# Four more channels kept on the chip and stored, in place of an accumulating DMA

**Trace summary.** How to read it: one execution, slowest core, us unless ns; L and a number is a source line. 1 busy time by engine, 2 the same in 40 slices (tenths; PEclk the granted TensorE clock), 3 DMA queues, 4 the chain that set the end, 5 groups by cost and what they waited for, 6 DMA issues and landing times.

```text
span 71.8 us, 1333 instructions; the slowest of 8 cores (70.0 to 71.8 us)
## 1 busy us (share of the span) xinstructions
PE 59.2 (82%) x418; PEld 56.5 (79%) x418; DVE 50.1 (70%) x114; ACT 43.0 (60%) x112; POOL 36.9 (51%) x65
## 2 busy tenths in 40 slices
PE   4999699139996999999998999999999999990000
PEld 4999499039994999999996988789999999980000
DVE  2962278494288579998899999334899998978000
ACT  3990536900891999999999440031699996590000
POOL 6900110399740999999899853000000798359100
PEclk9999999975899999999999999999999999999995
DMA  0799999999999899999859799989992389997992
GB/s 5 240 220 235 260 302 343 304 346 333 320 330 319 291 348 372 340 305 336 291 156 219 147 256 176 194 215 146 214 322 98 17 112 111 147 156 135 156 258 78
DMA packets 7766, 16.42 MB, mean 229 GB/s; under 512 B 848, under 2 KB 3408, under 8 KB 7760
## 3 DMA queue, kind: packets, MB, share of 16 engines
q1 hardware_dynamic: 6752, 14.71, 71.6%
q0 software_dynamic: 864, 1.57, 17.2%
q10 hardware_dynamic: 144, 0.07, 0.5%
HBM read 13.13 MB, written 3.67 MB: 234 GB/s over the span
## 4 chain that ended last, share of the span: by engine, by line
PE 53%; DMA 13%; DVE 12%; POOL 3%; SPq 3%; issue 3%; ACT 2%; POOLq 2%; DVEq 0%; ACTq 0%
PE ps L1264 43%; DMA bands<-bands_dram 13%; DVE bn L824 5%; PE ps L1139 5%; SPq L432 3%; DVE bands L941 3%; DVE stage L1043 2%; ACT stage L553 2%; POOLq L182 2%; POOL stage L807 1%; POOL scale L655 1%; DVE xn L866 1%; PE ps L1093 1%; PE ps L1106 1%; PE ps L1085 1%
## 5 line engine op out<-in xcount | busy, mean ns | idle before, releaser
L1264 PE MATMUL ps<-bands,xT 128*128 128x192 f32 (+1 forms) x256 | 42.4, 314 | 2.6 <-DMA bands<-bands_dram 2.6
L1264 PEld LDWEIGHTS ps<-bands,xT 128*128 128x128 f32 x256 | 38.0, 195 | 3.1 <-DVE xT L417 2.8
L824 DVE BATCH_NORM_STATS2 bn<-stage 128x6 f32<-128x512 f32 x24 | 15.4, 682 | 1.9 <-DMA stage<-x_rows_dram 1.9
L799 POOL DMA_DIRECT2D out_dram<-stage x6 | 5.4, 900 | 14.7 <-DVE stage L1043 14.1
L1139 PE MATMUL ps<-pack_b_sb,xn 128*128 128x128 f32 x54 | 7.9, 273 | 0.7 <-DVE xn L866 0.7
L541 ACT COPY y_own<-ps 128x384 f32<-128x384 f32 x12 | 5.6, 472 | 4.6 <-PE ps L1264 4.6
L655 POOL TENSOR_TENSOR scale<-var_eps,minus_half 128x1 f32<-128x1 f32 (+3 forms) x4 | 4.1, 1024 | 6.9 <-DVE var_eps L855 6.9
L417 ACT COPY xT<-ps 128x512 f32<-128x512 f32 (+2 forms) x12 | 5.9, 496 | 2.5 <-PE ps L1139 2.4
L1139 PEld LDWEIGHTS ps<-pack_b_sb,xn 128*128 128x128 f32 x54 | 6.3, 140 | 1.0 <-DVE xn L866 1.0
L1273 PE MATMUL ps<-ones_sb 128*128 128x128 f32 x36 | 6.1, 349 | 1.0 <-POOL ones_sb L645 1.0
L1273 PEld LDWEIGHTS ps<-ones_sb 128*128 128x128 f32 x36 | 5.9, 262 | 1.0 <-POOL ones_sb L645 1.0
(11 more groups left out here) (96 smaller groups left out, 72.4 us busy)
## 6 DMA issues: line engine op xcount, KB each, us to landing
stage<-x_rows_dram SPq DMA_DIRECT2D x12, 512.0 KB, 14.7
out_dram<-x_tiles_dram SPq DMA_DIRECT2D x2, 768.0 KB, 10.5
bands<-bands_dram SPq DMA_DIRECT2D x8, 140.0 KB, 10.2
stage<-x_rows_dram SPq DMA_DIRECT2D x4, 256.0 KB, 11.0
stage<-x_rows_dram SPq DMA_DIRECT2D x1, 1024.0 KB, 10.8
out_dram<-stage POOLq DMA_DIRECT2D x4, 256.0 KB, 5.6
bands<-bands_dram SPq DMA_DIRECT2D x8, 110.0 KB, 10.9
xT<-xT SPq DMA_DIRECT2D x2, 288.0 KB, 7.0
```

Of the source, the lines that this page charges most:

```text
L799: nc.gpsimd.dma_start(t["out"][:, first:first + n, :], mix[:, first:first + n, :], accum_op=ALU.add).then_inc(accumulated, 16)
L824: last = nc.vector.bn_stats(bn6[:, q, j, half, :], x_slot(q)[:, j, half * 512:half * 512 + 512])
L1264: ins = nc.tensor.matmul(pairs[:, :, places, :], xT[:, c, parity, m * BC:m * BC + P], rhs, start=(n == 0), stop=(n == 3))
```

**Timings so far.**

| | before |
|---|---|
| median of 3 runs | 74.57 us |
| the profiled execution | 73.55 us |
| span of the slowest core in it | 71.8 us |
| spans of the 8 cores | 70.0 to 71.8 us |
| busy PE, DVE, ACT, POOL | 59.2, 50.1, 43.0, 36.9 us |
| DMA moved, mean rate | 16.42 MB, 229 GB/s |
| accumulating DMA (software queue) | 1.57 MB, 17.2% of the 16 engines' span |
| plain DMA (hardware queue) | 14.71 MB, 71.6% |

**Computes.**

```python
v = group_norm(x, G=32)                       # x: (32, 128, 32, 32) f32
x3 = dwconv(v, w3, b3, 1); x5 = dwconv(v, w5, b5, 2); x7 = dwconv(v, w7, b7, 3)
g = mean(pointwise(concat(x3, x5, x7)), over pixels)
weights = softmax(mish(g @ w_a1.T + b_a1) @ w_a2.T + b_a2)     # 3 per image
out = x + weights[:, 0] * x3 + weights[:, 1] * x5 + weights[:, 2] * x7
```

**Patch.** Channels 24-27 join the kept units: their x is loaded (12 kept tiles instead of 8), VectorE adds onto it, GpSimd adds `mix`, and SyncE stores it. Their accumulating DMA is gone and `out` is filled with x for 20 channels, in two parts of 10, instead of 24. ScalarE makes `mix` of channels 0-1 ahead of channels 24-27, of 2-3 behind them, and of 28-29 last. GpSimd finishes channels 0-3, then 24-27, then 28-29; the stores go in the order 0-3, 24-27, 30-31, 28-29.

```diff
-WEIGH_ORDER = (1, 2, 3, 4, 5, 6, 7, 8, 0)
-FROM_X = (0, 8)
+WEIGH_ORDER = (1, 2, 3, 4, 5, 6, 7, 0, 8)
 WHOLE = 9
-DMA_ADDED = ((1, 2), (3,), (4,), (5,), (6,), (7,))
-STORED_ORDER = (8, 9, 0)
-X_KEPT_AT = {0: 0, 8: 4, 9: 6}
+DMA_ADDED = ((1, 2), (3,), (4,), (5,), (6,))
+STORED_ORDER = (0, 7, 9, 8)
+X_KEPT_AT = {0: 0, 7: 4, 8: 8, 9: 10}
+KEPT = 12
-FILLED = (slice(4, 16), slice(16, 28))
+FILLED = (slice(4, 14), slice(14, 24))
...
-        x_kept = stage[:, 1, 0, :].rearrange("p (c x) -> p c x", x=P)
+        x_kept = stage[:, 1, 0:2, :].rearrange("p j x -> p (j x)").rearrange("p (c x) -> p c x", x=P)
...
-            sp.dma_start(x_kept[:, KEPT_FROM:, :], t["x_tiles"][:, OC - KEPT_FROM:OC, :]).then_inc(x_kept_in, 16)
+            sp.dma_start(x_kept[:, KEPT_FROM:KEPT, :], t["x_tiles"][:, OC - KEPT + KEPT_FROM:OC, :]).then_inc(x_kept_in, 16)
...
-            def weigh(u):
+            def weigh(u, done=0, stop=None):
...
-                for c in range(first, first + n):
+                for c in range(first, first + n)[done:stop]:
...
-                last.then_inc(weighed, 1)
+                if stop is None:
+                    last.then_inc(weighed, 1)
...
             for u in WEIGH_ORDER:
-                weigh(u)
+                if u == 7:
+                    weigh(0, 0, 2)
+                weigh(u, 2 if u == 0 else 0)
...
+            add_threes(0)
+            add_threes(7)
             add_threes(8)
-            add_threes(0)
```

**Predicted.** Vector engines and DMA engines, still carrying accumulating transfers, were taken to finish nearly together at the end. 1.1 us of DMA work saved less about 0.2 us of later additions gave 0.9 us off 74.57: 73.7 us, range 72.7 to 74.9.

**Outcome.** Faster: a run takes 1.0% less time than it did.

The changed kernel took 73.53 us at the median (72.7 to 75.56, 17 runs) where the kernel before took 74.57 us (73.62 to 77.8, 17 runs). The ratio is 0.9898, with a 95% interval from 0.9862 to 0.9933: 1.0%, or about 0.8 us of the 74.57 us, is gone, and an unchanged time lies outside the interval.

The account below looks back on a forecast made before the run.

Parts of the forecast that it names:

- the sum: At the kernel's end: 1.1 us of DMA work saved, less about 0.2 us of later additions, making 0.9 us.
- The price of 256 KB accumulated: DMA engines, 62 to 72 us: the accumulating transfer taken away was said to cost about 1.8 us.
- The price of 256 KB stored: DMA engines, 62 to 72 us: the plain store added was said to cost 0.75 us.
- The engines' path: Vector engines at the end: VectorE still ends at 66.3 us, GpSimd near 66.4 us, last store issued at nearly the same time.
- later additions: Additions on the engines near the kernel's end come later, taking about 0.2 us off the gain.
- transfer balance: DMA engines at the end: 1.8 us accumulated against 0.75 us stored, about 1.1 us less.
- the first reason: Last store at the end: being half as large was one of two reasons for landing in 3.5 to 4 us, not 4.6.
- The time to landing: Kernel before, last store: 4.6 us from its issue's end at 67.2 us to landing, closing the 71.8 us span.
- The way to the other side: GpSimd's three additions each stretch half a us, last store issued 1.5 us later: 76.1 us; chance of slower 0.05.

Follow-up runs that it names:

- the second execution of the new order alone: Kernel before with only the new order of weighing, adding and storing, channels 24-27 still accumulated, timed again: 74.92 us against 75.44 us, ratio 0.9987.

**Why the prediction came close.**

The main cause of the measured gain is the accumulating DMA of channels 24-27 that is gone. In the kernel before, the DMA engines were still carrying accumulating transfers when the last stores were issued, and the stores ended behind them. Taking that one transfer out of the kernel before, with nothing in its place, brought the time to 0.9789 of it (0.9667 to 0.9910) and the last accumulating landing from 5.18 to 3.36 us after TensorE's end, in the mean of the eight cores. The plain store that does the work in the change gives part of this back: the last store lands 1.97 us behind the last accumulating transfer instead of 1.25 us. The balance is 0.96 us at the last landing and 0.92 us at the end of the span; by the ratio of 0.9898 the runs saw 0.8 us, with an interval from 0.5 to 1.0 us.

The predicted time was 73.7 us, 0.9 us less than before; the measured one was 73.53 us. The mechanism was right, and that the sum came so close is in part luck, since two small errors in it cancel. Point by point, in means of the eight cores unless said otherwise:

- The price of 256 KB accumulated was put at 1.8 us of all DMA engines, from the software queue's 1.00 MB in 7.1 us. Measured: 1.82 us (5.18 to 3.36) with the transfer left out, 1.68 us in the change. Right.
- The price of 256 KB stored was put at 0.75 us. Measured: 0.72 us (1.25 to 1.97). Right: the added store's full share of the engines shows in the gap behind the accumulating transfers.
- The engines' path was to stay as it was, with 0.2 us taken off the gain for later additions. That term was mis-sized: it measured near nothing. VectorE ended 1.78 us after TensorE in both kernels, GpSimd's last addition ended sooner and not later (1.64 us after TensorE instead of 2.07 us), and the last store's issue began 2.30 us after it instead of 2.20 us, by 0.9 us later on one core and not at all on the other seven. Without the term the sum would have been 1.1 us, where the traces gave 0.96 us. So a transfer balance 0.14 us too large met a deduction of 0.2 us that wasn't there.
- The last store was to land in 3.5 to 4 us instead of 4.6, for two reasons: it "is half as large and finds less traffic ahead". Measured from its issue it landed in 3.56 us instead of 4.59. The step that failed is the first reason. With the new order alone the last store also has 128 KB, and it took 4.44 us; with the old order and channels 24-27 kept it has 256 KB, and it took 3.79 us. So its size was worth about 0.2 us of the 1.0 us, and the accumulating transfer ahead of it 0.8 to 0.9 us. And even those 0.2 us were no gain in the kernel's time: with the new order alone the last landing came 6.83 us after TensorE's end, where it had come at 6.79 us, and the time was 0.9987 of before (0.9928 to 1.0047). What counts is when the accumulating queue is done and how much is stored in all, not which store is last.
- The time to landing was read from the wrong end: 4.6 us were added to the end of the last store's issue (67.2 us) to reach the span's 71.8 us, but they run from the start of that issue, at 66.7 us. The last landing came at 71.4 us, and the rest of the span lies behind it. The forecast doesn't hang on this.
- The way to the other side, GpSimd's three additions stretched by half a us each, did not happen. The three took 3.48 us on the profiled core, where two had taken 2.15 us, so the third cost 1.33 us, close to the 1.2 us that the prediction gave it.

The page of the profile alone would have told less: the slowest cores' spans are 71.8 and 71.6 us. The slowest core after the change had a granted clock of 0.936 for the whole span against 0.962, and that clock was lower before 30 us and full behind.

**What to carry to other kernels.**

When the last transfers are plain stores beside accumulating ones, ask which queue holds the DMA engines and price both kinds by their bytes and the time of their packets in that very stretch: here 256 KB cost 1.8 us accumulated and 0.7 us stored. Putting a store in place of an accumulating transfer pays only the difference, and reordering the stores behind it paid nothing here. Where the TensorE clock differs between executions, measure the tail from TensorE's last matmul on every core, not from the span of the slowest one.

**What the runs showed of the hardware.**

The gap from the last accumulating landing to the last store's landing is nearly a constant for a given amount stored. Where 8 tiles are stored it was 1.33 us on seven of eight cores in the second execution of the new order alone and 1.04 to 1.33 us in the kernel before; where 12 are stored it was 1.98 us on seven of eight cores in both executions of the change and in the one with the order of before, where the eighth core had 2.84 us. These are close to the time that the stores' packets took as a mean of the 16 DMA engines, 1.48 us (14.8% of 10 us) and 2.13 us (21.3% of 10 us). It fits one reading: on the engine that finished its accumulating work last, nearly all its stores came behind, while other engines were already done with theirs. In the mean of the cores, 73% of the stores' packets had ended before the last accumulating one did in the kernel before, and 35% in the changed one. This is argued from the gap, since the records used here don't tell the engines apart.

The Trainium skill, "DMA: Bandwidth & Descriptors", section "Issuing engines are not separate DMA queues", says that transfers issued from different engines run on the same 16 DMA engines. This trace agrees: from 66 to 68 us GpSimd's queue took 105.1% of them, summed over its packets' times, and SyncE's stores got 2.3%, while with the accumulating transfer of channels 8-13 left out of the changed kernel the stores had 51.8% in that stretch. The same page, section "Queues, rings and completion order", says that a DMA engine goes round between the queues that have work, packet by packet. The start of the stores speaks against an even turn here. With the transfer of channels 8-13 left out, so that hardly any accumulating work remained, the first packet of the stores began 0.8 us after the first store's issue. In the kernel before it began only after 2.2 us, and between 0.8 us after the issue and that first packet 61 to 112 accumulating packets began on each core, some four to seven for each DMA engine. That the stores' packets were ready by 0.8 us there too is argued from the other run, not measured.
